# Query and key biases moved from the read-out of a projection into the projection itself, in an eight-core macaron block

## The chip, the cores and the metric

The kernel runs as one program on the eight cores of a Trainium2 chip, each with its own share of the tokens and no exchange between them. A core has five engines that run side by side and wait for one another through semaphores: TensorE (PE, with its weight loads as PEld), VectorE (DVE), ScalarE (ACT), GpSimd (POOL) and SyncE (SP, which here only issues transfers). The metric is the device time of the slowest core in microseconds, as a median over runs. The profile is that of one execution, on its slowest core.

## The reference

A macaron block on `x` of shape (4, 512, 128):

```python
x = x + 0.5 * ffn(layernorm(x))      # mixture of 8 experts, top 2, plus a shared expert
x = x + attn(layernorm(x))           # 16 heads of 8, learned relative positions
x = x + 0.5 * ffn(layernorm(x))      # the same mixture again

qkv = x @ qkv_w.T + qkv_b            # in attn; q, k, v of 16 heads
logits = einsum(q, k) / sqrt(8)
pos = shifted(einsum(q_pos, rel_emb))   # q_pos: unscaled queries; +-99 positions reach
out = softmax(logits + pos) @ v
out @ proj_w.T + proj_b
```

All of it is float32. `q_pos` takes the queries in another order of tokens than `q`, so a core projects queries twice: once for its "afar" tokens (for `pos`) and once for its own.

## The kernel before

A core owns 256 tokens (`OWN`, two tiles) and also needs 256 afar tokens and 100 halo tokens as keys. The first mixture therefore runs twice, as job 0 (afar and halo, 356 columns) and job 1 (own, 256 columns); attention follows; job 2 is the second mixture on the own tokens. Every job has 24 units of 128 hidden rows. For a unit TensorE makes six products (each of two weight matrices as a rounded part and a low part, `up`, L940, L941, L944), ScalarE a tanh (L801), VectorE two operations that end in `g` (L669, L683), GpSimd a multiply by the gate (L539), and five units later TensorE adds the unit into the result (`down`, L977).

The order of work is written out by hand as one list, `STEPS`; each engine walks the list and executes, in that order, the steps it has a part in. `ffn_rounds` makes one round per unit; `all_steps` then appends other steps to the end of chosen rounds, by `put` at a given round and by `spread_out` over a stretch of rounds. Two rings bound how far TensorE runs ahead: in job 0 `up` of a unit waits for the `g` of the unit three before it (`up_ring`, three pairs of PSUM banks), in job 1 for four before. Small results share three PSUM banks in turn (`MISC`); the wait for a bank to be free is `left_bank`.

A projection (`proj`, 16 of them: four each of afar, halo, q and k) is one float32 product, L1001. Its result is kept for every channel in four copies: which copy of a query or key holds the part rounded to fp32r and which the rest is told by columns of the per-partition table `part`. ScalarE reads PSUM twice: `hi` (L849) with the bias added, rounded to fp32r, and `lo` (L851) with masked scale and bias. VectorE's `combine` (L698) makes the stored copy from `hi` and `lo`. `hi` and `lo` are rings of two, so the read-out of projection n waits for the `combine` of n-2. `combining` puts the `combine` of a projection behind the next projection in the list.

The afar projections stand in rounds 37 to 42 (job 1 begins with round 24), the products with the relative embedding (`piece`, L1019) between and behind them; the halo projections in rounds 44 to 50; q and k after job 1. ScalarE copies the pieces to `rl` (L860); these go out to memory (`rel_rows`) and come back skewed (`band`), all issued on SP's queue. The head steps add `band` to the products of q and k (`score`, L719). `relr` (L790, L793, L758) splits the relative embedding in rounds 16, 18 and 20 of job 0; its first step also scales and masks the biases (L752 to L754).

## Time and profile before

| | us |
|---|---|
| runs | 202.99, 200.63, 200.09 (median 200.63) |
| profiled execution | 199.32 |
| its span, slowest core | 197.5 (cores 193.7 to 197.5) |
| busy: PE / PEld | 170.1 (86%) / 136.9 (69%) |
| busy: DVE / ACT / POOL | 116.6 (59%) / 94.1 (48%) / 87.1 (44%) |
| chain that ended last, by engine | PE 60%, DMA 16%, DVE 8%, SP's queue 5%, ACT 4%, issue 4% |

The execution's own time is 1.8 us more than the span of its slowest core: that much lies around the first and the last instruction. The median of the runs is 1.3 us above the profiled execution. The shares of busy time are means over stages with different limits: job 0 lasts until about 57 us of the span, job 1 until about 98, the pieces until about 103.6, then the transfers of the relative positions run until 132.5 with q, k and the first half of the heads beside them, then the second half, and job 2 from about 161.

### The profile page before, as it was taken

The numbers are of one execution on the slowest core, as the hardware profiler recorded it, in microseconds if no ns is written. First come the engines' busy times: TensorE is split into PE (matmuls) and PEld (weight loads), VectorE is DVE, ScalarE is ACT, GpSimd is POOL, SyncE is SP. The second block draws the span as 40 slices with busy tenths as digits, with TensorE's granted clock in tenths as the row PEclk, the third lists the DMA queues.
The fourth block names the chain that finished last, engine by engine and source line by source line (L and its number), as shares of the span: only waits on it lengthen the run. The fifth ranks groups of instructions, "written<-read, shape, count | busy, mean of one in ns | idle before, by whom it ended". The sixth has DMA issues, their size and how long they took to land.

```text
span 197.5 us, 3375 instructions; the slowest of 8 cores (193.7 to 197.5 us)
## 1 busy us (share of the span) xinstructions
PE 170.1 (86%) x1070; PEld 136.9 (69%) x1070; DVE 116.6 (59%) x348; ACT 94.1 (48%) x235; POOL 87.1 (44%) x117
## 2 busy tenths in 40 slices
PE   0397999999999998999799699809996989999993
PEld 0295988788887987888576456406674668899981
DVE  1427887868986687664542684017543137866760
ACT  2246376555653455778467743302543314554440
POOL 3283389565899464544130063006312010666560
PEclk9999999999999999999997975555597999999999
DMA  4999800000000000005599959950000000000000
GB/s 96 224 312 320 300 24 0 3 0 0 2 3 0 0 3 0 0 2 237 180 134 130 324 106 123 123 53 2 3 0 0 5 0 0 3 0 0 0 5 28
DMA packets 9362, 13.56 MB, mean 69 GB/s; under 512 B 1152, under 2 KB 7808, under 8 KB 9344
## 3 DMA queue, kind: packets, MB, share of 16 engines
q1 hardware_dynamic: 9056, 13.23, 30.2%
q8 instruction: 9, 0.15, 0.4%
q10 hardware_dynamic: 288, 0.11, 0.2%
q14 instruction: 9, 0.07, 0.1%
HBM read 9.44 MB, written 3.90 MB: 68 GB/s over the span
## 4 chain that ended last, share of the span: by engine, by line
PE 60%; DMA 16%; DVE 8%; SPq 5%; ACT 4%; issue 4%; POOL 1%; DVEq 0%; ACTq 0%; POOLq 0%
PE bank L977 16%; PE bank L940 9%; PE bank L941 9%; PE bank L944 8%; DMA band<-rel_rows 7%; DMA rel_rows<-rl 6%; DMA band<-w_in 4%; PE bank L1053 4%; PE bank L959 3%; PE bank L1075 2%; SPq L499 2%; PE bank L1019 2%; DVE xn L612 2%; PE bank L1001 1%; DVE hs L669 1%
## 5 line engine op out<-in xcount | busy, mean ns | idle before, releaser
L539 POOL TENSOR_TENSOR g<-g,weight 128x256 f32<-128x256 f32 (+1 forms) x66 | 52.9, 821 | 45.1 <-ACT weight L823 22.2
L940 PE MATMUL bank<-xhi,w_hi 128*128 128x256 f32 (+1 forms) x144 | 57.9, 402 | 2.9 <-DVE g L683 1.0
L801 ACT ACTIVATE th<-bank 128x256 f32<-128x256 f32 (+1 forms) x72 | 29.6, 412 | 40.3 <-PE bank L944 35.4
L977 PE MATMUL bank<-g,w 128*128 128x256 f32 (+1 forms) x144 | 46.9, 413 | 1.0 <-POOL g L539 0.9
L669 DVE SCALAR_TENSOR_TENSOR hs<-th,bank 128x256 f32<-128x256 f32 (+1 forms) x72 | 32.5, 452 | 20.5 <-ACT th L801 20.3
L941 PE MATMUL bank<-xhi,w_lo 128*128 128x256 f32 (+1 forms) x144 | 44.5, 309 | 0.0
L944 PE MATMUL bank<-xlo,w_hi 128*128 128x256 f32 (+1 forms) x144 | 44.4, 308 | 0.0
L940 PEld LDWEIGHTS bank<-xhi,w_hi 128*128 128x128 f32 x144 | 28.4, 197 | 8.8 <-DVE g L683 2.5
L683 DVE TENSOR_TENSOR g<-hs,bank 128x256 f32<-128x256 f32 (+1 forms) x66 | 30.1, 456 | 6.5
L941 PEld LDWEIGHTS bank<-xhi,w_lo 128*128 128x128 f32 x144 | 28.7, 199 | 3.4 <-issue 0.2
L944 PEld LDWEIGHTS bank<-xlo,w_hi 128*128 128x128 f32 x144 | 28.4, 197 | 0.1
L867 ACT ACTIVATE g<-bank 128x256 f32<-128x256 f32 (+1 forms) x32 | 13.4, 438 | 24.7 <-PE bank L1053 23.8
L977 PEld LDWEIGHTS bank<-g,w 128*128 128x128 f32 x144 | 22.4, 189 | 3.0 <-POOL g L539 1.9
L719 DVE CUSTOM_DVE_ANT_0 weight<-bank,band 128x328 f32<-128x328 f32 x16 | 7.4, 496 | 15.7 <-DMA band<-rel_rows 9.8
L560 POOL TENSOR_TENSOR weight<-weight,smax 128x328 f32<-128x328 f32 x8 | 6.5, 814 | 19.3 <-DVE smax L719 19.3
L526 POOL TENSOR_TENSOR rstd<-ve,mhalf 128x3 f32<-128x3 f32 (+2 forms) x6 | 4.2, 705 | 20.3 <-DVE ve L603 20.3
L1040 PE MATMUL bank<-k,q 32*128 32x228 f32 (+1 forms) x32 | 6.5, 518 | 7.0 <-DVE smax L719 6.9
L560 POOL TENSOR_TENSOR sc<-sc,smax 128x228 f32<-128x228 f32 x8 | 4.8, 594 | 16.0 <-DVE smax L719 16.0
L1075 PE MATMUL bank<-g,v 128*32 128x128 f32 (+1 forms) x160 | 11.2, 358 | 0.2 <-ACT g L867 0.2
L917 PE MATMUL bank<-ident,xn 128*128 128x128 f32 x7 | 2.0, 372 | 10.4 <-DVE xn L612 10.4
L775 ACT CAST w_hi<-band 128x384 fp32r<-128x384 f32 (+3 forms) x16 | 7.8, 508 | 6.5 <-DMA band<-w_in 6.3
L1040 PEld LDWEIGHTS bank<-k,q 32*128 32x128 f32 x32 | 3.4, 245 | 10.1 <-issue 7.2
(96 smaller groups left out, 237.6 us busy)
## 6 DMA issues: line engine op xcount, KB each, us to landing
rel_rows<-rl SPq DMA_DIRECT2D x4, 920.0 KB, 7.7
band<-rel_rows SPq DMA_DIRECT2D x9, 215.0 KB, 9.5
band<-w_in SPq DMA_DIRECT2D x10, 192.0 KB, 6.7
w<-w_in SPq DMA_DIRECT2D x2, 384.0 KB, 8.3
wide<-wide_in SPq DMA_DIRECT2D x1, 768.0 KB, 12.0
band<-w_in SPq DMA_DIRECT2D x2, 256.0 KB, 8.0
w<-w_in SPq DMA_DIRECT2D x1, 512.0 KB, 9.7
band<-w_in SPq DMA_DIRECT2D x2, 224.0 KB, 9.0
```

The lines of the kernel that those rows point to most:

```text
L539: nc.gpsimd.tensor_tensor(gc[0:m, at, 0:w], g[0:m, n % G_RING, 0:w], weight[0:m, UNITS[u][0][0], 0:w], ALU.mult).then_inc(s_gc, 1)
L560: nc.gpsimd.tensor_tensor(at, at, smax[:, n % SMAX_RING:n % SMAX_RING + 1].broadcast_to(at.shape), ALU.subtract).then_inc(s_low[1], 1)
L669: nc.vector.scalar_tensor_tensor(hs[0:m, n % 2, 0:w], th[0:m, n % TH_RING, 0:w], 1.0, bank[0:m, b1, c1:c1 + w], ALU.add, ALU.mult).then_in ...
L683: nc.vector.tensor_tensor(to, hs[0:m, n % 2, 0:w], h3, ALU.mult).then_inc(s_g, 1)
L801: nc.scalar.activation(th[0:m, n % TH_RING, 0:w], bank[0:m, b1, c1:c1 + w], ACT.Tanh, scale=0.5).then_inc(s_th, 1)
L867: nc.scalar.activation(pT[:, n % PT_RING, 0:w], bank[:, TURN_BANK + n % 2, 0:w], ACT.Exp).then_inc(s_pT, 1)
L940: mm(out, hi_w[:, cols], hi_x, start=True, stop=False)
L941: mm(out, lo_w[:, cols], hi_x, start=False, stop=False)
L944: ins = mm(out, hi_w[:, cols], lo_x, start=False, stop=True)
L977: mm(bank[:, Y_BANK, 0:w], w2[0:m, u, :], hidden, start=(u == 0), stop=(u == NU - 1)).then_inc(s_y, 1)
L1040: mm(bank[:, DOT_BANK + row, 0:count], q[r, j, qt * P:(qt + 1) * P], k[r, j, k0:k0 + count], start=True, stop=True).then_inc(s_s, 1)
L1075: ins = mm(bank[VW * row:VW * (row + 1), O_BANK[part], j * P:(j + 1) * P], v[0:m, kt, n % H, :], pT[0:m, n % PT_RING, kt * P:(kt + 1) * P] ...
```

## The change

The 16 biases per row of heads no longer enter at the read-out. They come in as a new input, `rows_in` (16 partitions by 1024, of which partitions 0 and 8 hold the bias rows). In rounds 17 and 19 of job 0 the new step `rows` splits them: ScalarE makes a constant `ones` and the rounded copy `hi` of the rows (and in the second step scales the key weights `wk` in place), VectorE masks the raw rows and puts the rounded part on partitions 0 to 7 and the rest on 8 to 15. Every projection then is two products into one bank: `rows` times `ones` (a contraction over 16 partitions, fp32r), and the float32 product as before. ScalarE's read-out is one masked `hi`; VectorE's `combine` takes the low part straight from PSUM and adds `hi`. `lo` is gone, and so are the three bias operations of `relr`. `combine` stands directly behind its own projection, and a PSUM bank is free when `combine` has read it. The input `rows` is one more transfer on SP's queue, ahead of `rel` and `wide`.

```diff
-SMALL_AT = [0, E, E + 6, E + 6 + NJ, E + 6 + 2 * NJ, E + 6 + 2 * NJ + E * E]
+SMALL_AT = [0, E, E + 6, E + 6 + E * E]
...
 def combining(steps):
     out = []
-    for i, step in enumerate(steps + [()]):
+    for step in steps:
         out.append(step)
-        if i and steps[i - 1][0] == "proj":
-            out.append(("combine", *steps[i - 1][1:]))
-    return [step for step in out if step]
+        if step[0] == "proj":
+            out.append(("combine", *step[1:]))
+    return out
...
-        (16, ("relr", 0)), (18, ("relr", 1)), (20, ("relr", 2)), (26, ("pad",)))
+        (16, ("relr", 0)), (18, ("relr", 1)), (20, ("relr", 2)), (26, ("pad",)),
+        (17, ("rows", 0)), (19, ("rows", 1)))
...
-    afar = afar[:-3] + [("piece", 0), ("piece", 1)] + afar[-3:] + [("piece", m) for m in range(2, PAIRS)]
+    afar = afar[:-2] + [("piece", 0), ("piece", 1)] + afar[-2:] + [("piece", m) for m in range(2, PAIRS)]
...
             if kind == "proj":
-                eng.wait_ge(s_lo, PROJS.index(step) + 1)
+                eng.wait_ge(s_qk, PROJS.index(step) + 1)
...
+            sp.dma_start(rows_raw[:], rows_d).then_inc(s_rows, 16)
             sp.dma_start(rel, rel_d).then_inc(s_rel, 16)
... (VectorE)
-                keep = part[:, 0:1] if what in ("q", "afar") else part[:, 3:4]
-                dve.wait_ge(s_lo, n + 1)
-                nc.vector.scalar_tensor_tensor(to, hi[:, n % 2, 0:w].bitcast(F32), keep, lo[:, n % 2, 0:w],
+                own = part[:, 2:3] if what in ("q", "afar") else part[:, 4:5]
+                dve.wait_ge(s_hi, n + 1)
+                nc.vector.scalar_tensor_tensor(to, bank[:, misc_bank("proj", what, j), 0:w], own, hi[:, n % 2, 0:w].bitcast(F32),
                                                ALU.mult, ALU.add).then_inc(s_qk, 1)
...
-                if i == 0:
-                    dve.wait_ge(s_small, 16)
-                    nc.vector.tensor_scalar(bks[:], bk, SCALE, None, ALU.mult).then_inc(s_bias, 1)
-                    nc.vector.tensor_scalar(bq_lo[:], bq, part[:, 2:3], None, ALU.mult).then_inc(s_bias, 1)
-                    nc.vector.tensor_scalar(bk_lo[:], bk, part[:, 5:6], None, ALU.mult).then_inc(s_bias, 1)
...
+            def rows_steps(a):
+                at = slice(a * NJ * P, (a + 1) * NJ * P)
+                dve.wait_ge(s_small, 16)
+                dve.wait_ge(s_rhi, a + 2)
+                nc.vector.tensor_scalar(rows_raw[:, at], rows_raw[:, at], part[0:2 * HD, 2:3], (1.0, SCALE)[a], ALU.mult,
+                                        ALU.mult).then_inc(s_rmask, 1)
+                dve.wait_ge(s_rmask, a + 1)
+                nc.vector.scalar_tensor_tensor(rows[:, at], hi[0:2 * HD].bitcast(F32).rearrange("p a w -> p (a w)"),
+                                               part[0:2 * HD, 0:1], rows_raw[:, at], ALU.mult, ALU.add).then_inc(s_bias, 1)
... (ScalarE)
+            def rows_steps(a):
+                if a == 0:
+                    act.wait_ge(s_ones, 1)
+                    nc.scalar.copy(ones[:], v[0:2 * HD, 0, 0:NQ // VW, :].rearrange("p h d -> p (h d)")).then_inc(s_rhi, 1)
+                    act.wait_ge(s_rows, 16)
+                if a == 1:
+                    act.wait_ge(s_bias, 1)
+                nc.scalar.activation(hi[0:2 * HD].rearrange("p a w -> p (a w)"), rows_raw[:, a * NJ * P:(a + 1) * NJ * P], ACT.Copy,
+                                     scale=(1.0, SCALE)[a]).then_inc(s_rhi, 1)
+                if a == 1:
+                    act.wait_ge(s_wide, 16)
+                    nc.scalar.activation(wk, wk, ACT.Copy, scale=SCALE).then_inc(s_wk, 1)
...
                 act.wait_ge(s_p, n + 1)
-                nc.scalar.activation(hi[:, n % 2, 0:w], at, ACT.Identity, scale=scale,
-                                     bias=bias[:, j:j + 1]).then_inc(s_hi, 1)
-                nc.scalar.activation(lo[:, n % 2, 0:w], at, ACT.Identity, scale=scale_lo,
-                                     bias=bias_lo[:, j:j + 1]).then_inc(s_lo, 1)
+                nc.scalar.activation(hi[:, n % 2, 0:w], bank[:, misc_bank("proj", what, j), 0:w], ACT.Identity,
+                                     scale=keep).then_inc(s_hi, 1)
... (TensorE)
-                pe.wait_ge(s_wide, 16)
+                query, w = what in ("q", "afar"), tokens.shape[-1]
+                pe.wait_ge(s_bias, 2)
+                at = j * P if query else (NJ + j) * P
+                mm(bank[:, b, 0:w], rows[:, at:at + P], ones[:, 0:w], start=True, stop=False)
+                pe.wait_ge(s_wk, 1)
                 pe.wait_ge(s_xnT2, 1 if what in ("afar", "halo") else 2)
-                mm(bank[:, b, 0:tokens.shape[-1]], (wq if what in ("q", "afar") else wk)[:, j, :], tokens,
-                   start=True, stop=True).then_inc(s_p, 1)
+                mm(bank[:, b, 0:w], (wq if query else wk)[:, j, :], tokens, start=False, stop=True).then_inc(s_p, 1)
```

Three places in the order of instructions. The first is VectorE in rounds 16 to 18 of job 0; `hs` and `g` are a unit's two operations, `w_lo` the last low part of the weights, `above`, `rank` and `gsum` the gating of job 1. Before:

```order
L746 TENSOR_TENSOR w_lo<-band,w_hi 128x448
L752 TENSOR_SCALAR bks<-small 128x4
L753 TENSOR_SCALAR bq_lo<-small 128x4
L754 TENSOR_SCALAR bk_lo<-small 128x4
L669 SCALAR_TENSOR_TENSOR hs<-th,bank 128x356
L683 TENSOR_TENSOR g<-hs,bank 128x356
L650 TENSOR_TENSOR above<-above,level 128x128
L653 TENSOR_REDUCE rank<-above 128x16
L654 TENSOR_REDUCE gsum<-gp 128x2
L669 SCALAR_TENSOR_TENSOR hs<-th,bank 128x356
L683 TENSOR_TENSOR g<-hs,bank 128x356
```

and with the change:

```order
L750 TENSOR_TENSOR w_lo<-band,w_hi 128x448
L673 SCALAR_TENSOR_TENSOR hs<-th,bank 128x356
L687 TENSOR_TENSOR g<-hs,bank 128x356
L654 TENSOR_TENSOR above<-above,level 128x128
L657 TENSOR_REDUCE rank<-above 128x16
L658 TENSOR_REDUCE gsum<-gp 128x2
L764 TENSOR_SCALAR rows_raw<-rows_raw,small 16x512
L767 SCALAR_TENSOR_TENSOR rows<-hi,small,rows_raw 16x512
L673 SCALAR_TENSOR_TENSOR hs<-th,bank 128x356
L687 TENSOR_TENSOR g<-hs,bank 128x356
```

Three operations of four columns leave from ahead of unit 17, and two of 512 columns come in ahead of unit 18; the same two come in once more ahead of unit 20.

The second is TensorE in rounds 39 to 41, around the third afar projection. Before:

```order
L977 MATMUL bank<-g,w 128x256
L1001 MATMUL bank<-xnT_afar,wide 128x256
L940 MATMUL bank<-xhi,w_hi 128x256
L941 MATMUL bank<-xhi,w_lo 128x256
L944 MATMUL bank<-xlo,w_hi 128x256
L940 MATMUL bank<-xhi,w_hi 128x256
L941 MATMUL bank<-xhi,w_lo 128x256
L944 MATMUL bank<-xlo,w_hi 128x256
L977 MATMUL bank<-g,w 128x256
L1019 MATMUL bank<-relr,q_afar 128x200 x4
```

and with the change:

```order
L996 MATMUL bank<-g,w 128x256
L1021 MATMUL bank<-ones,rows 128x256
L1024 MATMUL bank<-xnT_afar,wide 128x256
L959 MATMUL bank<-xhi,w_hi 128x256
L960 MATMUL bank<-xhi,w_lo 128x256
L963 MATMUL bank<-xlo,w_hi 128x256
L959 MATMUL bank<-xhi,w_hi 128x256
L960 MATMUL bank<-xhi,w_lo 128x256
L963 MATMUL bank<-xlo,w_hi 128x256
L996 MATMUL bank<-g,w 128x256
L1041 MATMUL bank<-relr,q_afar 128x200 x2
```

A product with a contraction over 16 partitions stands between a `down` and a projection, both over 128 partitions. Pieces 0 and 1 stood together in one round and now stand in two.

The third is ScalarE at the end of job 1; the copy into `weight` is the `join`, which the last gated unit waits for. Before:

```order
L801 ACTIVATE th<-bank 128x256
L801 ACTIVATE th<-bank 64x256
L849 ACTIVATE hi<-bank,bks 128x100
L851 ACTIVATE lo<-bank,bk_lo,small 128x100
L823 COPY weight<-weight 32x256
L849 ACTIVATE hi<-bank,bks 128x100
L851 ACTIVATE lo<-bank,bk_lo,small 128x100
L827 COPY yT<-bank 128x256
```

and with the change:

```order
L811 ACTIVATE th<-bank 128x256
L870 ACTIVATE hi<-bank,small 128x100
L811 ACTIVATE th<-bank 64x256
L870 ACTIVATE hi<-bank,small 128x100
L846 COPY weight<-weight 32x256
L870 ACTIVATE hi<-bank,small 128x100
L850 COPY yT<-bank 128x256
```

One `hi` instead of `hi` and `lo` stands between the last tanh and the join.

## Rows read from the trace of the kernel before

**Rows 1.** The chain that ended last, in order of time: start us, us, what.

```profile
103.64 11.47 DMA rel_rows<-rl
```

**Rows 2.** Waits of the whole span: who <- whom, us in total, times, longest.

```profile
DVE weight L719 <- DMA band<-rel_rows: 9.8, 1, 9.8
```

**Rows 3.** Busy time by stretch: stretch, its us, engines' busy (instructions), PEclk, DMA, GB/s.

```profile
45.00:57.00 12.00, 12.00 (x66) 10.09 (x65) 10.81 (x29) 6.65 (x14) 8.68 (x11) 1.00 0.01 2
77.00:88.00 11.00, 10.94 (x74) 9.55 (x73) 6.68 (x16) 8.25 (x22) 4.83 (x7) 1.00 0.00 1
```

**Rows 4.** DVE in rounds 16 to 21: start us, us, engine, line, what [idle before].

```profile
48.16 0.17 DVE L752 TENSOR_SCALAR bks<-small 128x4 f32<-128x4 f32 x1
...
48.50 0.52 DVE L669 SCALAR_TENSOR_TENSOR hs<-th,bank 128x356 f32<-128x356 f32 x1
...
50.78 0.53 DVE L683 TENSOR_TENSOR g<-hs,bank 128x356 f32<-128x356 f32 x1
...
55.93 0.53 DVE L683 TENSOR_TENSOR g<-hs,bank 128x356 f32<-128x356 f32 x1
```

**Rows 5.** PE in the same stretch: the first product of units 21 and 24.

```profile
51.65 0.59 PE L940 MATMUL bank<-xhi,w_hi 128*128 128x356 f32 x1
...
57.02 0.55 PE L940 MATMUL bank<-xhi,w_hi 128*128 128x256 f32 x1
```

**Rows 6.** Instructions of single lines: count, ns min/median/max, first and last start; forms.

```profile
L727 DVE TENSOR_SCALAR sc<-sc,smax x8: 332/336/338, 113.5 to 122.4; 128x228 f32<-128x228 f32 x8
L727 DVE TENSOR_SCALAR weight<-weight,smax x8: 386/388/389, 133.3 to 148.0; 128x328 f32<-128x328 f32 x8
L698 DVE SCALAR_TENSOR_TENSOR q<-hi,small,lo x4: 483/484/486, 106.3 to 111.3; 128x256 fp32r<-128x256 f32 x4
L758 DVE SCALAR_TENSOR_TENSOR relr<-relr,small,rl x1: 1046/1046/1046, 54.3 to 54.3; 128x800 fp32r<-128x800 f32 x1
L790 ACT CAST relr<-rl x1: 856/856/856, 45.7 to 45.7; 128x800 fp32r<-128x800 f32 x1
```

**Rows 7.** DVE and POOL on SBUF operands at the same time, and DVE alone.

```profile
18.24 0.55 DVE L746 TENSOR_TENSOR w_lo<-band,w_hi 128x384 fp32r<-128x384 f32 x1
...
27.77 1.02 POOL L521 TENSOR_TENSOR w_lo<-band,w_hi 128x384 fp32r<-128x384 f32 x1
27.88 1.32 DVE L746 TENSOR_TENSOR w_lo<-band,w_hi 128x384 fp32r<-128x384 f32 x1
```

**Rows 8.** PE and its weight loads in rounds 42 to 44 of job 1.

```profile
84.84 0.28 PE L941 MATMUL bank<-xhi,w_lo 128*128 128x256 f32 x1
...
85.97 0.28 PE L941 MATMUL bank<-xhi,w_lo 128*128 128x256 f32 x1
86.08 0.28 PE L944 MATMUL bank<-xlo,w_hi 128*128 128x256 f32 x1
...
87.08 0.30 PEld L1019 LDWEIGHTS bank<-relr,q_afar 32*128 32x128 f32 x4 [0.33 <-issue]
...
87.71 0.28 PE L941 MATMUL bank<-xhi,w_lo 128*128 128x256 f32 x1
...
97.44 0.29 PEld L977 LDWEIGHTS bank<-g,w 64*128 64x128 f32 x2 [0.33 <-issue]
```

**Rows 9.** PE's weight loads in front of pieces 0 and 1.

```profile
82.52 0.42 PEld L1019 LDWEIGHTS bank<-relr,q_afar 32*128 32x128 f32 x4 [0.44 <-ACT lo L851]
```

**Rows 10.** The end of job 1: ACT's read-out and join, POOL's last gated unit, PE.

```profile
94.81 0.35 ACT L849 ACTIVATE hi<-bank,bks 128x100 fp32r<-128x100 f32 x1 [0.77 <-DVE k L698]
...
95.51 0.40 ACT L823 COPY weight<-weight 32x256 f32<-32x256 f32 x1
...
96.04 0.72 POOL L539 TENSOR_TENSOR g<-g,weight 128x256 f32<-128x256 f32 x1 [2.12 <-ACT weight L823]
...
96.81 0.30 PEld L977 LDWEIGHTS bank<-g,w 128*128 128x128 f32 x2 [1.07 <-POOL g L539]
```

**Rows 11.** Slices of the DMA engines' busy share in tenths, 4.9 us each.

```profile
DMA  4999800000000000005599959950000000000000
```

More of the change, by code:

```diff
@@ L348, in build_program @@
         small = sb("small", [P, SMALL_AT[-1]])
-        gate, part, bq, bk, tri = (small[:, c0:c1] for c0, c1 in zip(SMALL_AT, SMALL_AT[1:]))
+        gate, part, tri = (small[:, c0:c1] for c0, c1 in zip(SMALL_AT, SMALL_AT[1:]))
         tri = tri.rearrange("p (a b) -> p a b", a=E)
@@ L353, in build_program @@
         wq = wq.rearrange("p (j c) -> p j c", j=NJ); wk = wk.rearrange("p (j c) -> p j c", j=NJ)
-        bks = sb("bks", [P, NJ]); bq_lo = sb("bq_lo", [P, NJ]); bk_lo = sb("bk_lo", [P, NJ])
+        rows = sb("rows", [2 * HD, 2 * NJ * P], F32R); ones = sb("ones", [2 * HD, NQ], F32R)
         relr = sb("relr", [P, NJ, RW], F32R)
@@ L397, in build_program @@
         s_whi = [sem("s_w1_hi"), sem("s_w3_hi")]; s_wlo = [sem("s_w1_lo"), sem("s_w3_lo")]
+        s_rows, s_rhi, s_rmask, s_wk = (sem(f"s_{n}") for n in ("rows", "rhi", "rmask", "wk"))
         s_afar, s_bias, s_relr, s_ones, s_fill, s_pad, s_neg = (
@@ L405, in build_program @@
             sem(f"s_{n}") for n in ("h", "th", "hs", "g", "gc", "y", "yT", "back", "add"))
[L406 to L407 removed]
+        s_tr2, s_xnT2, s_p, s_hi, s_qk, s_v, s_vb = (
+            sem(f"s_{n}") for n in ("tr2", "xnT2", "p", "hi", "qk", "v", "vb"))
         s_r, s_rl = sem("s_r"), sem("s_rl")
@@ L838, in proj @@
             def proj(what, j):
-                query = what in ("q", "afar")
-                scale, bias, scale_lo, bias_lo = (1.0, bq, part[:, 2:3], bq_lo) if query else (SCALE, bks, part[:, 5:6], bk_lo)
+                keep = part[:, 0:1] if what in ("q", "afar") else part[:, 3:4]
                 n = PROJS.index(("proj", what, j))
                 w = projected(what, j).shape[-1]
-                at = bank[:, misc_bank("proj", what, j), 0:w]
                 if n == 0:
-                    act.wait_ge(s_bias, 3)
+                    act.wait_ge(s_bias, 2)
                 if n >= 2:
@@ L879, in oturn @@
                 nc.scalar.copy(onT[:, qt, :], bank[:, OTURN_BANK[qt], 0:P]).then_inc(s_onT, 1)
-            steps = {"high": high_weights, "flip_high": flip, "whole": whole, "relr": relr_steps, "gate_exp": gate_exp, "hidden": hidden, "spread": spread, "join": join, "drain": drain, "turned": turned, "proj": proj,
+            steps = {"rows": rows_steps, "high": high_weights, "flip_high": flip, "whole": whole, "relr": relr_steps, "gate_exp": gate_exp, "hidden": hidden, "spread": spread, "join": join, "drain": drain, "turned": turned, "proj": proj,
                      "piece": piece, "exp": exp, "keep": keep, "oturned": oturn}
@@ L1129 @@
         part[:, c, :, 5] = SCALE * (c // 2)
-    small = [a["ffn_gate_w"].T, part.reshape(P, 6), copies(bqkv[0])[:, :, 0].T, copies(bqkv[1])[:, :, 0].T,
+    small = [a["ffn_gate_w"].T, part.reshape(P, 6),
              np.broadcast_to(np.tril(np.ones((E, E), np.float32), -1).reshape(1, E * E), (P, E * E))]
@@ L1140 @@
         rels.append(copies(rel.reshape(H * HD, RW)).transpose(1, 0, 2).reshape(P, NJ * RW))
+    rows = np.zeros((2 * HD, 2, NJ * P), np.float32)
+    for at in (0, HD):
+        rows[at] = [copies(bias)[:, :, 0].reshape(-1) for bias in bqkv[:2]]
+    same["rows"] = rows.reshape(2 * HD, -1)
     tokens = a["attn_x"].reshape(B * N, D)
```

9 lines of the change are left out of this document (4 added, 5 removed).

## The prediction, as it was put on record

> **What bounds the kernel now.** I read the chain of waits first. It runs through TensorE down to the last pieces; there their transfer takes over [rows 1]. Until 103.64 us, then, whatever holds TensorE up goes into the time in full. After that the chain is transfers, and VectorE waits 9.8 us for the skewed rows in front of the second half of the heads [rows 2]. That wait covers the q and k projections and the first half of the heads. So of the 16 projections the four afar ones and the four halo ones count, which stand in job 1, and the eight of q and k do not.
>
> The stretches come second. In 45 to 57, where job 0 meets the gating of job 1, TensorE is busy 12.00 of 12.00 us, but VectorE 10.81 too, while ScalarE has 6.65 [rows 3]. In 77 to 88, where the afar projections stand, TensorE is busy 10.94 of 11.00, with VectorE at 6.68 and ScalarE at 8.25. In both stretches the change has to be priced on TensorE, and in the first on VectorE as well.
>
> The timeline comes third, for how far VectorE is behind. Unit 18's `g` ends at 50.78 + 0.53 = 51.31, and unit 21, which waits for it, begins at 51.65 [rows 4, 5]. Unit 21's `g` ends at 56.46; unit 24, the first to use its banks again, begins at 57.02. The slack is 0.34 and 0.56 us. None of VectorE's rows there carries an idle time [rows 4]. What is put on VectorE here beyond some half a microsecond holds TensorE up.
>
> **The change part by part.**
>
> *Preparing the rows on VectorE.* Added twice: a mask over 512 columns and a combination of two SBUF tensors over 512 columns; 16 partitions take the time of 128. The mask is of the kind of L727, 336 ns at 228 columns and 388 at 328 [rows 6]: 0.52 ns per column, so 388 + 184 x 0.52 = 484 ns. The combination is of the kind of L698 (484 ns at 256) and L758 (1046 at 800): 1.03 ns per column, 484 + 256 x 1.03 = 748 ns. One step is 1.23 us, two are 2.46. Removed are the three bias operations, from 48.16 to 48.50, 0.34 [rows 4]. The net is 2.12 us, all of it ahead of unit 20. With it unit 18's `g` ends 1.23 - 0.34 = 0.89 late, so unit 21 starts 0.55 late; unit 21's `g` ends at 58.58, so unit 24 starts 1.56 late instead of 2.12.
>
> To this comes a cost that I can only bound. VectorE's operations on two SBUF tensors take 0.55 us alone and 1.32 beside an operation of GpSimd [rows 7], 0.77 more. GpSimd is busy 8.68 of the 12.00 us [rows 3], and four new operations could each meet one; but old ones that meet one now may escape. I take half of one such wait, 0.4. Job 0 pays 2.0. The ends are 0.7 (if the shorter rows of both lines already hold, 484 and 336 ns: 2 x 0.82 - 0.34 - 0.56) and 3.9 (three waits more, 1.56 + 3 x 0.77).
>
> *The same on ScalarE.* Four new instructions: `ones`, two of 512 columns, the scaling of `wk`. None can exceed 0.86 us, the cast of 800 columns [rows 6], so 3.4 at most, in a stretch where it has 12.00 - 6.65 = 5.35 free. The second step waits for VectorE's first; behind it stand `wk` and the tanh of unit 20, which VectorE reaches only after its second rows step. Zero; if that cover were gone, one tanh would be late by less than 1 us. VectorE's mask waits for ScalarE's copy, which is issued behind the tanh of unit 17 while VectorE is still at that unit. Zero.
>
> *The extra transfer.* One issue on SP's queue and 64 KB ahead of `rel` and `wide`. The queue's transfers are over by the sixth slice, some 30 us [rows 11], and `rel` is first read at 45.7 [rows 6]. Zero.
>
> *The extra product on TensorE.* It contracts over 16 partitions, between products over 128. The rows show what leaving and re-entering the full array costs: from one unit's L941 to the next it is 1.13 us in round 42 (84.84 to 85.97), and 1.74 where two pieces over 32 partitions stand between (85.97 to 87.71) [rows 8]. In front of the pieces weight loads idle 0.33, as they do in front of a product over 64 partitions. Of the 0.61 extra, the four products stream 4 x 0.09 (0.11 for 256 columns, 85.97 to 86.08, so 0.09 for 200); the two changes of shape cost the other 0.25. A `rows` product is then 0.11 + 0.25 = 0.36; I take 0.40, since one product alone leaves less to run under its exit. Ends: 0.11 (no cost of shape) and 0.61 (the whole excursion).
>
> By the Trainium skill, TensorE: Matmul & The Clock Gate, section Back-to-back issue gap, 256 columns would take 256 / 2.4 + 2.5 = 109 ns, an estimate from that page, and the four afar products would then cost 0.44 instead of 1.6. The page TensorEngine Tiling (Array Packing), section Key Properties, says that a change of tiling mode drains the engine; the gaps of 0.33 side with that one.
>
> Before the last unit of job 1: four afar at 0.40 = 1.6; the first halo one follows pieces, whose shape it shares, 0.05; the second 0.3; pieces 0 and 1 in two rounds, one excursion more, 0.25. The wait in front of piece 0 is 0.44 and should shrink to the 0.33 of any piece [rows 9, 8]: -0.1. Sum 2.1.
>
> *What ScalarE and the new order give back.* The end of job 1 hangs on the join. ScalarE's read-out ahead of it idles 0.77 for a `combine` two projections back, then `hi` and `lo` take it from 94.81 to 95.51; GpSimd idles 2.12 for the join and TensorE 1.07 for GpSimd [rows 10]. With `combine` earlier the 0.77 goes, with `lo` gone half of the 0.70, less 0.3 for that projection's own `rows` product: the join comes 0.8 earlier. What is late next is TensorE itself: two halo `rows` products, 0.6, now stand in its 1.07. It resumes 1.07 - 0.6 = 0.47 earlier. Give-back 0.45.
>
> *Zero by cover.* The other read-outs and combines of afar and halo lie beside a full TensorE, as do the waits on `s_bias` and `s_wk`, met some 20 us earlier. A bank is now held until `combine`, which stands in the same round and is two rounds ahead of the next user. The q and k products and read-outs lie under the 9.8 us [rows 2]; a smaller `small` and less scratch move nothing.
>
> **Sum.** 2.0 + 2.1 - 0.45 = 3.65, say 3.7 us, on the profiled execution's 199.3 (span 197.5 and 1.8 around it): 203.0. The runs lie higher than that execution, by 0.8, 1.3 and 3.7; I add 0.9 for a typical run and forecast **203.9 us**. The measurement tells changes of about 2% apart, 4.0 us; 3.7 is just inside.
>
> **Rivals.**
>
> *A, ScalarE's relief decides (the other side, faster).* If VectorE had 2.1 us to spare in 45 to 57, and a change of shape cost nothing beside a read-out that TensorE waits for, only give-backs would be left: the 0.44 in front of piece 0 and the whole 1.07 of the end, 1.5, less 0.5 for streaming five products: -1.0, so 199.2. For it: ScalarE at 8.25 of 11.00 in the afar stretch, and a chain that visits ScalarE before the end of job 1. Against: the slack of 0.34 and 0.56. It decides once VectorE's net falls under 0.5 us. 0.11, of it 0.03 beyond 2%.
>
> *B, the small products stream.* The 0.33 then belongs to the pieces' three waits and not to the shape; seven products save 0.25 to 0.29 each, about 1.5 in all after the idle end has hidden two: 202.4. Against: the product over 64 partitions has one wait, not three, and the same 0.33 [rows 8]. This is the rule of the Trainium skill's page TensorE: Matmul & The Clock Gate quoted above, as a case. 0.16.
>
> *C, VectorE and GpSimd collide.* Each new operation on SBUF meets a gate multiply: 3.9 instead of 2.0 in job 0, so 205.8. For it: GpSimd at 8.68 of 12.00. Against: it takes a collision each time, at two steps two rounds apart. 0.15.
>
> *Forecast*, both stages pay: 0.58, from 202.2 to 205.6; I put 0.33 of it inside 2% and 0.25 beyond.
>
> **Numbers.** Slower by over 2%: 0.25 + 0.15 = 0.40. Within: 0.33 + 0.08 + 0.16 = 0.57. Faster: 0.03. The range 201.0 to 206.3 leaves out A and the upper part of C, and takes in the ends of the shape cost (203.9 - 1.5 and 203.9 + 1.1).
>
> **What would show it.** In job 0, idle time of TensorE released by `g` in front of units 21 to 24, adding up to about 2 us, and unit 24 starting at about 59. Were the idle under 0.5, the VectorE part is wrong. In the afar rounds, an idle weight load in front of each `rows` product and another behind it, with rounds 37 to 39 some 0.4 longer; without these B is right. At the end of job 1, TensorE's 1.07 shrunk to 0.5 or less. After the last piece the same transfer chain of about 29 us, with the q and k projections beside it; if VectorE no longer waited there, the q and k part would be wrong. The granted clock swings between its levels in the head stretch and the cores' spans differ by 3.8 us, which can hide or feign a microsecond.

## The result: 2.8% slower, and the profile after

The changed kernel takes 206.68 us (205.99 to 209.30, 4 runs) against 201.4 for the kernel before, measured beside it; the ratio, which goes by the fast runs alone and leaves out the one of 209.30 as slow, is 1.0279, with an interval of 1.023 to 1.0328. That is 5.6 us by the ratio and 5.3 by the medians. The forecast was 203.9 with a range up to 206.3, so the sign was right and the size too small by more than the range allows. The profiled execution took 206.67 us, its slowest core 204.8.

The page's first part for the changed kernel (busy us, share of the span, instructions):

```profile
PE 171.0 (83%) x1086; PEld 135.7 (66%) x1086; DVE 119.8 (58%) x349; ACT 89.7 (44%) x223; POOL 87.1 (43%) x117
```

TensorE is busy 0.9 us longer than before, VectorE 3.2 us longer, and ScalarE 4.4 us less. The loss can be read from none of these sums. The stretch of job 0 that answers to [rows 3], now until unit 24 starts, has idle TensorE where it had none, and a clock below full speed (columns as there):

```profile
45.00:61.10 16.10, 14.30 (x67) 11.40 (x66) 14.73 (x31) 8.60 (x18) 10.16 (x12) 0.89 0.00 1
```

VectorE's four new operations, in order of time (start us, us, engine, line, what; in such rows a bracket at the end holds the idle time before and what ended it):

```profile
50.01 1.65 DVE L764 TENSOR_SCALAR rows_raw<-rows_raw,small 16x512 f32<-16x512 f32 x1
51.69 1.30 DVE L767 SCALAR_TENSOR_TENSOR rows<-hi,small,rows_raw 16x512 fp32r<-16x512 f32 x1
...
56.20 0.47 DVE L764 TENSOR_SCALAR rows_raw<-rows_raw,small 16x512 f32<-16x512 f32 x1
56.70 0.74 DVE L767 SCALAR_TENSOR_TENSOR rows<-hi,small,rows_raw 16x512 fp32r<-16x512 f32 x1
```

and GpSimd at the time of the first two:

```profile
49.77 0.95 POOL L543 TENSOR_TENSOR g<-g,weight 128x356 f32<-128x356 f32 x1 [2.60 <-ACT weight L846]
50.66 0.73 POOL L559 MEMSET band<- 128x752 f32 x1
51.34 1.11 POOL L543 TENSOR_TENSOR g<-g,weight 128x356 f32<-128x356 f32 x1
```

The second step took 0.47 and 0.74 us, as the prediction had worked out (0.484 and 0.748). The first took 1.65 and 1.30, the same within 0.02 us on all eight cores, while GpSimd ran three operations without a break. The first products of units 21, 22, 23 and 24 on TensorE then read, one row each (the answer to [rows 5]):

```profile
54.11 0.43 PE L959 MATMUL bank<-xhi,w_hi 128*128 128x356 f32 x1 [1.79 <-DVE g L687]
...
56.33 1.02 PE L959 MATMUL bank<-xhi,w_hi 128*128 128x356 f32 x1
...
59.33 0.59 PE L959 MATMUL bank<-xhi,w_hi 128*64 128x356 f32 x1
...
61.11 0.55 PE L959 MATMUL bank<-xhi,w_hi 128*128 128x256 f32 x1
```

Unit 21 waits 1.79 us for `g`, and behind that idle time the granted clock fell on five of the eight cores. On the core shown it was 0.51 of full speed from 55.5 to 59.0, the lower of its two levels, 1.2 GHz: from 57.16 to 58.64 five products follow one another every 0.30 us, where otherwise it is 0.16.

In the afar rounds each `rows` product has the idle weight load in front that the prediction named, but no second one behind it. A round, from one `down` to the next, was 1.56 us before:

```profile
77.19 0.59 PE L977 MATMUL bank<-g,w 128*128 128x256 f32 x2
77.61 0.59 PE L1001 MATMUL bank<-xnT_afar,wide 128*128 128x256 f32 x2
...
78.75 0.60 PE L977 MATMUL bank<-g,w 128*128 128x256 f32 x2
```

and is 2.08 us with the change. TensorE, and then the weight load of the `rows` product:

```profile
81.33 0.59 PE L996 MATMUL bank<-g,w 128*128 128x256 f32 x2
81.86 0.38 PE L1021 MATMUL bank<-ones,rows 16*128 16x256 f32 x1
82.17 0.70 PE L1024 MATMUL bank<-xnT_afar,wide 128*128 128x256 f32 x2
...
83.41 0.59 PE L996 MATMUL bank<-g,w 128*128 128x256 f32 x2
```

```profile
81.85 0.18 PEld L1021 LDWEIGHTS bank<-ones,rows 16*128 16x128 f32 x1 [0.33 <-issue]
```

The chain that ended last now runs through VectorE's steps, and reads like [rows 1] behind the last piece (start us, us, what):

```profile
50.09 1.57 DVE rows_raw L764
51.69 1.30 DVE rows L767
...
110.38 13.01 DMA rel_rows<-rl
...
127.97 12.54 DMA band<-rel_rows
```

VectorE's wait for the band [rows 2] was 13.0 us on this core and 2.6 on the core where it was shortest; nowhere was it gone.

**Where the time went.** The executions were cut at points that every kernel has; the table holds means over the eight cores of one profiled execution each. The columns are: from the start to VectorE's last low part of the weights (47.63 in [rows 4]'s core); to the first product of job 1; to the last packet of the first half's second `rel_rows` write; to the last packet of the second half's band; to the first product of job 2. From there to the last compute instruction it is 32.8 us in all of them.

| kernel | start | job 0's end | to the 2nd write | to the band | to job 2 |
|---|---|---|---|---|---|
| before | 46.5 | 9.39 | 38.80 | 36.4 | 29.6 |
| changed | 46.4 | 13.05 | 41.82 | 36.2 | 30.0 |
| e1 rows late | 46.3 | 9.44 | 43.53 | 36.4 | 30.2 |
| e2 rows wide | 47.3 | 13.06 | 40.21 | 36.0 | 30.3 |
| e3 no product | 46.8 | 13.20 | 39.93 | 36.3 | 30.4 |
| e4 read-out | 46.1 | 9.49 | 39.55 | 36.1 | 29.7 |
| e5 late pieces | 46.6 | 9.39 | 38.90 | 36.3 | 30.2 |
| e6 before, scratch | 46.7 | 9.40 | 39.03 | 36.8 | 29.6 |
| e7 rows early | 51.0 | 9.44 | 41.91 | 36.5 | 30.2 |
| e8 rows early, wide | 51.1 | 9.44 | 40.14 | 36.1 | 30.1 |
| e9 clear late | 46.7 | 12.13 | 41.56 | 36.3 | 30.6 |
| e10 read early | 46.4 | 9.39 | 36.77 | 36.9 | 30.1 |
| e11 before early | 46.1 | 9.39 | 39.18 | 36.8 | 30.0 |

Between the first two rows the change lost 3.66 us in job 0 and 3.02 between job 1's start and that write. The first and the last column differ by chance from one execution to the next (their spread is 1.2 and 1.0 us among the kernels that changed nothing there), and the profiled execution of the kernel before took 199.3 us, 2.1 under the median of its runs: the pair differs by 7.3 us, the ratio says 5.6.

### The profile page after: what moved, and what is told of

Its sections match the earlier page's. It is cut to its first block, busy times and chain, and to the rows that moved or that the text cites. A ratio compares the mean times of both kernels' runs of the same rounds, so it can differ in the third digit from the quotient of the medians.

```text
span 204.8 us, 3415 instructions; the slowest of 8 cores (199.7 to 204.8 us)
## 1 busy us (share of the span) xinstructions
PE 171.0 (83%) x1086; PEld 135.7 (66%) x1086; DVE 119.8 (58%) x349; ACT 89.7 (44%) x223; POOL 87.1 (43%) x117
## 4 chain that ended last, share of the span: by engine, by line
PE 57%; DMA 16%; DVE 13%; SPq 5%; issue 4%; ACT 3%; POOL 1%; DVEq 0%; ACTq 0%; POOLq 0%
PE bank L996 15%; PE bank L959 9%; PE bank L963 8%; PE bank L960 8%; DMA rel_rows<-rl 6%; DMA band<-rel_rows 6%; DMA band<-w_in 4%; PE bank L978 3%; PE bank L1075 3%; SPq L503 2%; PE bank L1041 2%; PE bank L1024 2%; DVE hs L673 2%; PE bank L1097 2%; DVE xn L616 2%
## 5 line engine op out<-in xcount | busy, mean ns | idle before, releaser
L996 PE MATMUL bank<-g,w 128*128 128x256 f32 (+1 forms) x144 | 47.5, 417 | 0.2
L963 PE MATMUL bank<-xlo,w_hi 128*128 128x256 f32 (+1 forms) x144 | 45.0, 313 | 0.0
L687 DVE TENSOR_TENSOR g<-hs,bank 128x256 f32<-128x256 f32 (+1 forms) x66 | 30.1, 456 | 6.5
L996 PEld LDWEIGHTS bank<-g,w 128*128 128x128 f32 x144 | 23.0, 193 | 1.9 <-POOL g L543 0.8
L886 ACT ACTIVATE g<-bank 128x256 f32<-128x256 f32 (+1 forms) x32 | 12.6, 435 | 26.0 <-PE bank L1075 25.5
L1062 PE MATMUL bank<-k,q 32*128 32x228 f32 (+1 forms) x32 | 5.8, 433 | 12.3 <-DVE smax L723 12.2
L1062 PEld LDWEIGHTS bank<-k,q 32*128 32x128 f32 x32 | 3.1, 206 | 14.9 <-issue 12.7
L870 ACT ACTIVATE hi<-bank,small 128x256 fp32r<-128x256 f32 (+1 forms) x16 | 7.1, 443 | 9.3 <-PE bank L1024 9.3
L978 PE MATMUL bank<-ident,spread 128*128 128x128 f32 x56 | 11.0, 294 | 0.0
```

The source lines that it names most:

```text
L687: nc.vector.tensor_tensor(to, hs[0:m, n % 2, 0:w], h3, ALU.mult).then_inc(s_g, 1)
L886: nc.scalar.activation(pT[:, n % PT_RING, 0:w], bank[:, TURN_BANK + n % 2, 0:w], ACT.Exp).then_inc(s_pT, 1)
L963: ins = mm(out, hi_w[:, cols], lo_x, start=False, stop=True)
L978: ins = nc.tensor.transpose(bank[:, b, i * P:(i + 1) * P], comb[:, i, e:e + 1].broadcast_to([P, P]), ident[:])
L996: mm(bank[:, Y_BANK, 0:w], w2[0:m, u, :], hidden, start=(u == 0), stop=(u == NU - 1)).then_inc(s_y, 1)
L1062: mm(bank[:, DOT_BANK + row, 0:count], q[r, j, qt * P:(qt + 1) * P], k[r, j, k0:k0 + count], start=True, stop=True).then_inc(s_s, 1)
```

## The experiments

Each ratio is against the kernel before, measured beside that run.

**e1, the rows steps in job 1.**

```diff
-        (17, ("rows", 0)), (19, ("rows", 1)))
+        (28, ("rows", 0)), (30, ("rows", 1)))
```

> The changed kernel with the two rows steps in rounds 28 and 30 (job 1) in place of 17 and 19; nothing else differs. Theory: job 0 lost 3.7 us because the first rows step stood on VectorE where it had 0.34 us of slack and met GpSimd's work (its mask took 1.65 and its combination 1.30 us, the second step's 0.47 and 0.74). In job 1 VectorE idles 0.36 to 0.59 us in front of each unit and the ring is one unit longer. So from the last low part of the weights to job 1's first product it is 9.4 us again as before the change (13.1 with it), job 1 pays at most 0.5, and the run is 203.0 to 203.7 us. Rival 1, VectorE's work is paid wherever it stands: job 1 gets 2 to 3.7 us longer and the run stays at 205 to 206.7. Rival 2, the loss of job 0 comes from something else that came with the change (the transfer of the rows, the smaller scratch): 13.1 us and 206.7 stay.

Measured: 204.72 us, ratio 1.0144 (1.0074 to 1.0214), between the ranges of the theory and of rival 1. Job 0 is whole again, 9.44. But of the 3.6 us won there job 1 took 1.7 back (43.53 against 41.82), more than the 0.5 allowed. The weight load of a `down` shows where:

```profile
73.09 0.30 PEld L996 LDWEIGHTS bank<-g,w 128*128 128x128 f32 x2 [1.50 <-POOL g L543]
```

and GpSimd in front of it, which is late for VectorE's variance (`ve`) and holds five gated units behind its own step of the norm:

```profile
71.50 0.85 POOL L530 TENSOR_TENSOR rstd<-ve,mhalf 128x3 f32<-128x3 f32 x1 [2.79 <-DVE ve L607]
72.31 3.47 POOL L543 TENSOR_TENSOR g<-g,weight 128x256 f32<-128x256 f32 x5
```

The place in job 0 was the whole loss of job 0, but the work is not free in job 1 either: rival 2 is out, the theory and rival 1 are each half right.

**e2, the small product over 128 partitions.** The rows and ones get 128 partitions; the diff shows two of its lines.

```diff
-        rows = sb("rows", [2 * HD, 2 * NJ * P], F32R); ones = sb("ones", [2 * HD, NQ], F32R)
+        rows = sb("rows", [P, 2 * NJ * P], F32R); ones = sb("ones", [P, NQ], F32R)
...
-    rows = np.zeros((2 * HD, 2, NJ * P), np.float32)
+    rows = np.zeros((P, 2, NJ * P), np.float32)
```

> The changed kernel with the rows and the ones on 128 partitions, 112 to 126 of them zero in the rows, so that the small product contracts over 128 partitions like its neighbours. Theory: a rows product costs 0.52 us of TensorE in its round (2.08 us a round in place of 1.56), of which 0.11 is streaming and the rest the two changes of shape; four afar and three halo products then get 0.2 to 0.4 cheaper each, the idle weight load of 0.33 in front of them goes, and job 1 with the pieces shrinks by 1.6 to 2.4 us: 204.3 to 205.1 us. Job 0 stays at 13.1. Rival: the second product with its own weights costs half a microsecond whatever its shape: the rounds stay at 2.08 and the run at 206.7.

Measured: 205.37 us, ratio 1.0188 (1.0122 to 1.0254), a little above the range expected. The intervals of e2 and e3 overlap that of the changed kernel, so what they show rests on the traces. TensorE in two afar rounds:

```profile
82.49 0.59 PE L996 MATMUL bank<-g,w 128*128 128x256 f32 x2
82.73 0.47 PE L1021 MATMUL bank<-ones,rows 128*128 128x256 f32 x1
83.04 0.59 PE L1024 MATMUL bank<-xnT_afar,wide 128*128 128x256 f32 x2
84.17 0.59 PE L996 MATMUL bank<-g,w 128*128 128x256 f32 x2
```

```profile
82.70 0.19 PEld L1021 LDWEIGHTS bank<-ones,rows 128*128 128x128 f32 x1
```

A round is 1.68 us and the weight load has no idle time. So the second product itself costs 1.68 - 1.56 = 0.12 us and the shape of 16 partitions 0.40 more: 0.29 on the way in (from `down` to the `rows` product it is 0.53 in the changed kernel, 0.24 here) and 0.11 on the way out (from the projection to the next unit 0.35 and 0.24). The theory holds and its rival is out. To the second write the kernel is 1.6 us quicker than the changed one, which is four times 0.40.

**e3, no product.**

```diff
-                mm(bank[:, b, 0:w], rows[:, at:at + P], ones[:, 0:w], start=True, stop=False)
...
-                mm(..., tokens, start=False, stop=True).then_inc(s_p, 1)
+                mm(..., tokens, start=True, stop=True).then_inc(s_p, 1)
```

> The changed kernel without the rows products on TensorE (queries and keys then lack their biases); the rows steps, the order and the read-out stay. Theory: job 0 keeps its 13.1 us; the rounds of the afar projections are 1.56 us again, the stretch from job 1's first product to the last piece loses 2.2 us or a little more (ScalarE still reads out once), and with it some of the 1.1 us by which the transfers got longer: 203.4 to 204.5 us. If the transfers' 1.1 us are chance and not a consequence, their part stays as it is and the run is at 204.5. Rival: the products are hidden and job 0 is the whole loss: 206 to 206.7.

Measured: 205.28 us, ratio 1.0181 (1.0106 to 1.0256), above the 203.4 to 204.5 expected. To the second write it won 1.9 us (four times 0.52 would be 2.1); the last piece came 3.0 us earlier in its job than in the changed kernel, and of the further 1.1 us nothing arrived: the band still came 36.3 us after the second write. This is what pointed at the transfers.

**e4, the bias at the read-out after all.** No rows, no small products; ScalarE's `hi` is the masked, biased value and VectorE's combination adds the bias too.

```diff
-                nc.vector.scalar_tensor_tensor(to, bank[...], own, hi[...], ALU.mult, ALU.add)
+                nc.vector.scalar_tensor_tensor(to, bank[...], bias[:, j:j + 1], hi[...], ALU.add, ALU.subtract)
...
-                nc.scalar.activation(hi[...], bank[...], ACT.Identity, scale=keep)
+                nc.scalar.activation(hi[...], bank[...], ACT.Identity, scale=low, bias=bias_lo[:, j:j + 1])
```

> The changed kernel's order, its one read-out by ScalarE and its combination straight from PSUM, but with the biases added at the read-out: VectorE combines (bank + bias) - hi, ScalarE's hi is masked scale and bias, the key weights are scaled in round 19; no rows steps, no rows products, no rows transfer. Theory: only the relief is left. Job 0 is 9.4 us as before the change; job 1 to the last piece is 0.5 to 1.5 shorter than before (46.5 to 45.5 us in place of 47.0), transfers as before: 199.9 to 200.9 us against 201.4. Rival: ScalarE's read-out and the early combination bring nothing, or the split of the first two pieces into two rounds costs 0.25 and more: 201.4 to 201.9.

Measured: 201.17 us, ratio 0.9958 (0.9915 to 1.0): no difference that the interval can tell from none. Both stages are back, so the rows steps and the products carry nearly all of the loss. The relief of ScalarE, without its price, is worth at most 0.9% here. Rival A, in which this relief outweighs the rest, is out. To the second write it takes 0.75 us more than before: the first write starts 0.40 later, with pieces 0 and 1 in two rounds, the second one follows it 0.3 closer, and takes longer, 3.1 us against 2.4. The last piece does come 0.5 us earlier in its job, as expected, but e5 shows that this is worth nothing.

**e5, the last pieces later.**

```diff
-    steps += [..., ("back", 1), ("warm", 2, DOT_BANK)] + late[:2] + ...
+    steps += [..., ("back", 1), ("warm", 27, DOT_BANK)] + late[:2] + ...
```

> The kernel before with 25 more transposes of the identity on TensorE behind job 1, ahead of the pieces of the second half: they, q, k and the first half of the heads come about 2.8 us later (0.11 us each), nothing ahead of them changes. Theory: the transfers are one train that starts with the first half's second write; in all six traces so far the band lands 36.0 to 36.4 us after that write, while the last piece came 6.3 to 8.2 us after it. The last write queues behind the first half's band reads, so the last piece has some 4 to 5 us to spare and a delay of 2.8 is free: 201.4 to 201.9 us, the chain's row for the last write shrinks from 11.5 to about 8.7. Rival, the reading of the prediction: TensorE bounds the kernel until the last piece, so all of the delay is paid: 204.2 us.

Measured: 200.34 us, ratio 0.9943 (0.9905 to 0.9981). The last piece came 2.3 us later in its job, and nothing was paid; that it is even a little quicker than before is not explained. The chain of this kernel and its wait:

```profile
106.56 9.64 DMA rel_rows<-rl
...
120.77 12.89 DMA band<-rel_rows
```

```profile
DVE weight L719 <- DMA band<-rel_rows: 7.9, 1, 7.9
```

The queue's own issues tell it. Those of the kernel before (start, us from the first to the last issue, count):

```profile
88.62 4.31 SPq L489 DMA_DIRECT2D rel_rows<-rl  x2
96.28 5.08 SPq L499 DMA_DIRECT2D band<-rel_rows  x8
101.53 2.43 SPq L489 DMA_DIRECT2D rel_rows<-rl  x2
115.19 5.00 SPq L499 DMA_DIRECT2D band<-rel_rows  x8
```

and of e5:

```profile
96.49 5.18 SPq L499 DMA_DIRECT2D band<-rel_rows  x8
104.46 2.43 SPq L489 DMA_DIRECT2D rel_rows<-rl  x2
116.27 5.14 SPq L499 DMA_DIRECT2D band<-rel_rows  x8
```

The second half's writes are issued behind eight band reads of the first half that are still on the way. In the kernel before the write issued at 101.53 has its first packet at 107.93, when 1971 of the 2048 packets of those reads have started, and the write issued at 103.64 has it at 111.53. So 7.9 of the 11.47 us of [rows 1] are the queue. In every kernel of the table the last write starts 15.7 to 16.0 us after the first half's second write has ended, and runs for 3.2 to 3.7 us (means over the cores). The Trainium skill, DMA: Bandwidth & Descriptors, section Queues, rings and completion order, says that a DMA engine takes descriptors in the order of its ring; these starts agree.

**e6, the smaller scratch alone.**

```diff
-    nc = bacc.Bacc("TRN2", target_bir_lowering=False, num_devices=1)
+    nc = bacc.Bacc("TRN2", target_bir_lowering=False, num_devices=1, dynamic_dma_scratch_size=4096)
```

> The kernel before with the changed kernel's smaller scratch for transfers (4096), nothing else; it is also a second look at the kernel before. Theory: the scratch does nothing, the first half's second write takes 2.4 us as before (it took 3.1 to 3.5 in the kernels with the changed order, because an instruction fetch of 16 KB meets it there), and the run is 201.4 us. Rival: the smaller scratch slows that write, 3.1 us or more here too, and the run is 202.1 to 202.4.

Measured: 200.89 us, ratio 0.9995 (0.9969 to 1.0022), and the second write takes 2.65 us. The scratch makes no difference that shows.

**e7 and e8, the rows steps early, the second with wide rows.**

```diff
-        (17, ("rows", 0)), (19, ("rows", 1)))
+        (8, ("rows", 0)), (10, ("rows", 1)))
```

> The changed kernel with the rows steps in rounds 8 and 10 in place of 17 and 19. There a round takes TensorE 1.9 us against 1.56, and VectorE idles 0.7 to 0.9 us in front of most units. Theory: the 3.7 us of job 0 were the place; here they are absorbed, job 0 as a whole is as long as before (a loss of 0 to 0.8), job 1 is not touched (in rounds 28 and 30 it lost 1.6, because the norm of job 1 and GpSimd's gated units queued behind the rows there), the products still cost their 1.7 to 2.0 and the order 0.7: 203.0 to 204.0 us. Rival: VectorE's 2.1 us are paid in any place: 205 us and more, as with rounds 28 and 30 (204.7).

> Rows steps in rounds 8 and 10, and the rows on 128 partitions, so that the small product keeps the shape of its neighbours: both repairs at once. Theory: the two costs are separate and add up, so what is left is the order's 0.7 us and some 0.5 for streaming the products: 201.6 to 202.6 us. Rival, they overlap (one stage hides what the other loses): within 0.7 us of the better of the two alone, that is 203 us or more.

Measured: 208.84 us, ratio 1.0355 (1.0308 to 1.0402), and 207.29, 1.0293 (1.0235 to 1.035). Both expectations failed, and e7's rival held: it is the dearest place of the three, 4.6 us in the first column. The steps stand in front of the norm of the own tokens, whose result (`xn`) TensorE needs for its transposes:

```profile
41.41 0.66 PE L936 MATMUL bank<-ident,xn 128*128 128x128 f32 x2 [3.08 <-DVE xn L616]
```

In that idle time or at its end the granted clock fell here too, on six of the eight cores; on the one shown it is 0.76 as a mean over the 7 us from 38 to 45. VectorE's four operations took 1.01, 1.65, 0.47 and 1.31 us on that core, so GpSimd was met in this place as well. The idle time in front of most units, on which the expectation rested, was not slack: what waits there for VectorE is not the units but a step further down its queue. The second half of e8's theory holds: with the products' shape mended, the stretch to the second write falls by 1.8 us (41.91 to 40.14), and by 1.6 in e2.

**e9, one of GpSimd's operations moved away.**

```diff
-    spread_out([("clear", i + 1) for i in range(CLEAR_PARTS)], rounds, 20, 20 + 13)
+    spread_out([("clear", i + 1) for i in range(CLEAR_PARTS)], rounds, 24, 24 + 13)
```

> The changed kernel with GpSimd's clearing of the band spread over rounds 24 to 36 in place of 20 to 32; the rows steps stay in 17 and 19. One of those clears (0.73 us) stood between the two gate multiplies that the first rows step met. Theory: VectorE's operations on SBUF tensors wait for GpSimd's running ones to end, so with one of three gone the first step's mask and combination take 2.95 us no longer but 2.2 to 2.5, and job 0 gets shorter by the same amount, since what VectorE takes here is paid in full: from the last low part of the weights to job 1 12.4 to 12.7 us in place of 13.05, and the run 205.7 to 206.3 us. Rival: the 1.65 and 1.30 us are the first step's own (its data, its first use), whatever GpSimd does: 2.95 and 13.05 stay, 206.4.

Measured: 205.89 us, ratio 1.0267 (1.0209 to 1.0324); the verdict rests on the trace. VectorE's first step, GpSimd, and the first product of unit 21 on TensorE, on core 0:

```profile
48.90 0.98 DVE L764 TENSOR_SCALAR rows_raw<-rows_raw,small 16x512 f32<-16x512 f32 x1
49.92 1.32 DVE L767 SCALAR_TENSOR_TENSOR rows<-hi,small,rows_raw 16x512 fp32r<-16x512 f32 x1
```

```profile
48.66 2.05 POOL L543 TENSOR_TENSOR g<-g,weight 128x356 f32<-128x356 f32 x2 [2.62 <-ACT weight L846]
```

```profile
52.37 0.43 PE L959 MATMUL bank<-xhi,w_hi 128*128 128x356 f32 x1 [1.16 <-DVE g L687]
```

The mask went from 1.65 to 0.98 us, by the length of the clear (0.73) that no longer stood there; the step is 2.30, as expected. Job 0's end is 12.13, a little below the 12.4 to 12.7 expected: the wait of unit 21 is 1.16, and on none of the eight cores did the clock fall behind it. The rival, that the time is the step's own, is out for what the clear took; the 0.5 to 0.6 us that each of the two operations still has over the second step's 0.47 and 0.74 stand beside gate multiplies, which no run took away.

**e10 and e11, the first half's pieces in fewer rounds,** in e4 and in the kernel before.

```diff
-    spread_out(afar, rounds, end + 8, 2 * NU - 2)
+    spread_out(afar, rounds, end + 8, 2 * NU - 5)
```

> The kernel with the biases at the read-out (e4) and the afar projections and first half's pieces spread over rounds 37 to 42 in place of 37 to 45. Theory: the transfers' train starts with the first half's second write and is 36 us long; three rounds earlier it starts some 3 us earlier (a bare unit is 1.13 us), the last pieces then come about 10 us after that write, as in e5 where it cost nothing, and VectorE's wait for the band shrinks by as much: 197.0 to 198.5 us. Rival: ScalarE's copies pile up in the denser rounds, TensorE waits for banks, or the train gets longer by what it starts earlier: 200 to 201 us.

> The kernel before with the same spreading over rounds 37 to 42. Theory: the train starts earlier here too, but ScalarE reads every projection twice, so the denser rounds gain less: 198.0 to 199.5 us. Rival: ScalarE is full there (8.25 of 11 us before) and all of it is lost: 201 us.

Measured: e10 198.07 us, ratio 0.987 (0.9803 to 0.9937), as its theory said: the interval leaves out 1, though the gain is under 2%; e11 200.64, 0.9998 (0.9954 to 1.0041), as its rival said. The train starts 2.0 us earlier in e10 than in the kernel before and 2.8 earlier than in e4, and the gain arrives. The weight loads in front of pieces 0 and 1, in e11 and in e10:

```profile
83.10 0.42 PEld L1019 LDWEIGHTS bank<-relr,q_afar 32*128 32x128 f32 x4 [1.73 <-ACT lo L851]
```

```profile
81.40 0.30 PEld L1020 LDWEIGHTS bank<-relr,q_afar 32*128 32x128 f32 x4 [0.33 <-DVE q_afar L699]
```

With two read-outs per projection ScalarE is late by 1.73 in the denser rounds, with one there is only the 0.33 of any piece. The first write starts 1.0 us earlier than before in e11 and 2.5 in e10. In both the second write then takes longer, 4.6 and 4.4 us in place of 2.4, so e11, whose second write starts 1.8 us earlier, ends it 0.4 later: ScalarE's lateness stands between the two kernels, and the longer write is the rest of why e11 gains nothing. What the change did for ScalarE, together with its order of pieces and `combine`, which no run takes apart, is worth something once the rounds are dense.

## Why the forecast was too low, step by step

**VectorE's part of job 0: the mechanism held, the term was mis-sized.** The net of 2.12 us for the operations by themselves is right (0.47 and 0.74 where GpSimd is still). The contention was taken as half of one wait, 0.4; it was 1.65 + 1.30 - 0.47 - 0.74 = 1.74. Half a wait was a compromise with no case behind it: the first step is as long on every core, beside GpSimd's three operations on the one shown, and the second meets next to none. With it the net is 4.16 - 0.34 = 3.82 and, by the prediction's own slack of 0.56, unit 24 is 3.3 late. Measured are 3.4 on the three cores whose clock stayed up (12.77 against 9.39). Rival C's price for job 0, 3.9, comes nearest, but partly by luck: two of the four operations met GpSimd and not all, one of GpSimd's three was a clear and not a gate multiply, and 0.3 of the 3.66 is the clock. The Trainium skill, SBUF — State Buffer, section Who interferes with whom, says that VectorE and GpSimd exclude each other for a whole instruction when VectorE's runs in a mode that takes both port pairs, which a `tensor_scalar` such as the mask can, or when it reads two operands from SBUF while GpSimd's reads SBUF too. The mask agrees, which was 0.67 us shorter in e9 without the clear of 0.73.

**The clock: no step spoke of it.** The idle time that VectorE made was followed by a granted clock of 0.51. The five cores where that happened need 13.1 to 13.3 us, the three others 12.77: 0.3 us in the mean, and up to 0.5 on single cores. e2 repeats it, with 13.1 to 13.3 on the five cores whose clock fell and 12.8 on the three others.

**The rows product: right place, a little too cheap.** 0.52 us a round was measured where 0.40 was taken; four make 2.1 in place of 1.6. The streaming was right (0.11 taken, 0.12 in e2); the two changes of shape, read off the pieces as 0.25, cost 0.40. Rival B is wrong, the small product streams in 0.12 only where its shape is that of its neighbours. Of the two pages of the Trainium skill named in the prediction, the gap of the first, 109 ns, agrees with the 0.12 of e2, and the drain of the second with the idle 0.33 of the changed kernel, which e2 does not have.

**Pieces 0 and 1 in two rounds: right where it counts, by luck.** Taken were 0.25 - 0.1 = 0.15. In e4, which has the two rounds and no rows products, the first write starts 0.40 later than before, whatever ScalarE's relief gave back included. But the second write, with which the train starts, follows the first closer by 0.3 and so begins only 0.09 later; the prediction had no term for that.

**The second write: no step spoke of it.** It took 2.44 us before and 3.32 in the changed kernel, 0.88 more. The packets tell why, as far as they go. In both kernels an instruction fetch, one packet of 16 KB that takes 1.0 to 1.6 us, starts 2.3 to 2.8 us after the first write does. Before, the second write begins 3.96 us after the first, when the fetch has ended on every core; with the change it begins 3.71 us after, and the fetch is still running on seven of the eight cores. On core 0 the fetch lasts from 98.9 to 100.1 and the write begins at 99.7; one of its packets then took 1.2 us in place of 0.3. The kernels other than e10 and e11 bear this out on their 88 cores: on the 27 where the fetch had ended at least 0.1 us before the second write began, that write took 2.37 to 2.66 us, and on the 46 where it was still running 2.77 to 4.24. In e10 and e11, where practically all of the fetch falls into the write, it took 4.40 and 4.59. The order is what brought the write nearer: e4, which has the changed order and no rows, has 3.64 us between the starts and 3.11 for the write, while e5 and e6, in the old order, have 3.97 and 2.54 and 2.65. No experiment moved the fetch itself, so the fetch as the cause is read from the records.

**The end of job 1, and what bounds the kernel: the reading was wrong, by luck at no cost.** "Until 103.64 us, then, whatever holds TensorE up goes into the time in full" fails at e5. TensorE bounds the kernel until the first half's pieces; from then on the transfers are a train of 36 us, and the last pieces have room. The idle time of 1.07 in front of job 1's last units did go (ScalarE's join starts at 102.09, and no weight load of that stretch idles for `g`), but neither that give-back of 0.45 nor the halo products could count. The halo products had been taken at 0.35 ahead of that end, so the two nearly cancelled and the sum lost little by it.

**The rest.** ScalarE's instructions, the transfer of the rows and the smaller scratch cost nothing that shows, as said: e1 keeps the transfer and the scratch and has job 0 whole, and e6 has the scratch alone. The q and k part held in its outcome, as VectorE still waits for the band, but on five of the eight cores that wait was down to 2.6 to 4.0 us.

By the pair of traces the forecast should have read 3.66 + 3.02 = 6.7, by the ratio 5.6; it read 3.7. Contention (1.3 too little), the product (0.5), the second write (0.9, put at nothing) and the clock (0.3, put at nothing) are the difference to 6.7; the 1.1 us between 6.7 and 5.6 is not taken apart.

## What to carry to other kernels

An operation that VectorE gets in a full stretch is priced with the rows of GpSimd beside it, operation by operation, and not with a share of a possible wait; a wait that it makes for TensorE can cost again through the clock (1.79 us did on five of eight cores, 1.16 us on none). A row of the chain for a transfer holds its time in the queue, so before work on the engine ahead of it is called critical, look at what was issued on the queue before it, or delay that work and see. A saving on an engine that bounds nothing was worth having here only together with a change of order that makes it bound: e4 gives nothing that shows, e11 gives nothing, e10, which is both, gives 1.3%.

## What the runs showed of the hardware

- A product over 16 partitions between products over 128 costs 0.52 us in its round at full clock, the same over 128 with zero rows 0.12 (the changed kernel, e2).
- The q and k projections were at ScalarE's pace before, 0.83 us each. With one read-out and two products they are at TensorE's: 0.94 us at full clock, and 1.66 on core 2, whose granted clock was 0.50 in that stretch (stretch, its us, engines' busy, PEclk, DMA, GB/s):

```profile
109.00:122.00 13.00, 13.00 (x25) 6.51 (x25) 3.39 (x7) 3.33 (x7) 0.00 (x0) 0.50 0.89 189
```

  VectorE's wait for the band, which covers that stretch, was 2.6 to 4.0 us on five cores and 10.5 to 13.0 on the three others.
- Where a 16 KB packet of an instruction fetch was still running when a write of 128 packets began, the write took 2.8 to 4.2 us in place of 2.4 (46 cores against 27). That the fetch is the cause is read from the records, not from an experiment.
